# Output projection of a transformer tower: one float32 matmul pair replaced by six float16 matmuls on a split, placed one step later in the turn

### What does this kernel compute?

```python
h = _L0_tok_ref(x, ...)                                   # (16, 1024, 64)
h = h + _L0_attn_ref(_layernorm(h))                       # softmax(x x^T / 8) x, per sequence
h = h + _L0_ffn_ref(_layernorm(h), route_id, Wi, bi, Wr, br, Ws, bs, Wo, bo)

def _L0_ffn_ref(x, route_id, Wi, bi, Wr, br, Ws, bs, Wo, bo):
    h = relu(flat @ Wi.T + bi)                            # 64 -> 128
    for l in range(2):                                    # shared + routed expert + residual
        h = relu(shared + routed + h)                     # 128 -> 128
    out = h @ Wo.T + bo                                   # 128 -> 64: the output projection
```

### What was edited?

`h3`, the output of the second layer, is split by VectorE into `h3_hi` (float16, of h3/16) and `h3_lo` (float16, of what is left, unscaled). The weights are prepared once as three float16 parts: high and low of 1024 Wo, and 64 Wo for the low part of `h3`. The projection becomes three pairs of float16 matmuls that add up in `ps_c`, and ScalarE multiplies by 1/64 while it adds the bias. The projection moves behind the turn's last scores, the bias add behind the last exponentials, and the transposes into the next turn, behind its first scores. The last three sequences, behind the loop, keep the float32 projection for 13, 14 and 15.

```diff
--- before.py
+++ after.py
@@ -54,6 +54,8 @@
 PREP_PARTS = 25
 ENTRY = 4 * H + 2
 WI_SCALE = 64.0
+WO_SCALE = 64.0
+H3_SCALE = 16.0
 
 
 def tower(nc, x, w1, b1, ln_g, ln_b_col, w2, b2x2, route, wi_t, bi, experts, shared, wo_t, box2, row_mask, out):
@@ -89,6 +91,8 @@
         h2_hi = at("h2_hi", [P, T], F32R, 16 * T)
         h2_lo = at("h2_lo", [P, T], F32R, 20 * T)
         h3 = at("h3", [P, T], F32, 24 * T)
+        h3_hi = at("h3_hi", [P, T], F16, 28 * T)
+        h3_lo = at("h3_lo", [P, T], F16, 30 * T)
 
 
         ident = sb("ident", [P, P])
@@ -104,6 +108,7 @@
         wi_part = sb("wi_part", [P, 2, H], F16)
         bi_sb = sb("bi_sb", [P, 1])
         wo_sb = sb("wo_sb", [H, D])
+        wo_part = sb("wo_part", [H, 3, D], F16)
         bo_sb = sb("bo_sb", [P, 1])
         mask_sb = sb("mask_sb", [1, 2 * PARTS, ROWS])
         mask16 = sb("mask16", [1, 2 * PARTS, P], F16)
@@ -234,6 +239,8 @@
         s_h2 = sem("s_h2")
         s_l2 = sem("s_l2")
         s_h3 = sem("s_h3")
+        s_h3_hi = sem("s_h3_hi")
+        s_h3_lo = sem("s_h3_lo")
         s_wo = sem("s_wo")
         s_y = sem("s_y")
         s_ytt = sem("s_ytt")
@@ -643,6 +650,14 @@
                                   start=True, stop=True)
                 m.then_inc(s_wo, 1)
 
+            def outer_parts(b, bank):
+                wait(pe, s_h3_lo, b + 1)
+                for n, (t, x) in enumerate(((0, h3_hi), (1, h3_hi), (2, h3_lo))):
+                    for f in range(2):
+                        m = pe.matmul(bank[f * D:(f + 1) * D, :], wo_part[:, t, :], x[:, f * HALF:(f + 1) * HALF],
+                                      start=(n == 0), stop=(n == 2))
+                m.then_inc(s_wo, 1)
+
             def y_transposes(b, bank):
                 wait(pe, s_y, b + 1)
                 for j in range(NT // 2):
@@ -654,10 +669,12 @@
             def turn(i, q, has):
                 if has(0) and not (isinstance(i, int) and i == 0):
                     scores(i, q, 0)
+                if has(-4):
+                    y_transposes(i - 4, ps_c)
                 if has(-1):
                     context(i - 1, 1 - q, LATE)
                 if isinstance(i, int) and i == 2:
-                    pe.wait_ge(s_wi, 3)
+                    pe.wait_ge(s_wi, 6)
                     pe.wait_ge(s_load["ffn"], 16 * 5)
                 if has(-2):
                     inner(i - 2)
@@ -671,19 +688,18 @@
                 if has(0):
                     scores(i, q, 2)
                     context(i, q, EARLY)
-                if has(-3):
-                    wait(pe, s_ctxn, i)
-                    outer(i - 3, ps_c)
                 if has(0):
                     scores(i, q, 3)
                 if has(-3):
-                    y_transposes(i - 3, ps_c)
+                    wait(pe, s_ctxn, i)
+                    outer_parts(i - 3, ps_c)
                 if has(-2):
                     wait(pe, s_h3, 4 * (i - 2))
                     layer1(i - 2, q, (ps_a, ps_b))
 
             pipeline(pe, turn, *MAIN_LOOP)
             bank = [ps_s[:, s, f * HALF:(f + 1) * HALF] for s in range(2) for f in range(2)]
+            y_transposes(B - 4, ps_c)
             context(B1, Q1, LATE)
             inner(B2)
             ctx_transposes(B1)
@@ -804,12 +820,13 @@
                 relus(b, q, 0, h2, s_l1, s_h2_lo, NG, s_h2, banks)
 
             def relus2(b, q, banks):
-                relus(b, q, 1, h3, s_l2, s_wo, 1, s_h3, banks)
-
-            def add_bo(b, bank):
+                read = s_wo if isinstance(b, int) and b > B3 else s_h3_lo
+                relus(b, q, 1, h3, s_l2, read, 1, s_h3, banks)
+
+            def add_bo(b, bank, scale=1.0):
                 wait(act, s_wo, b + 1)
                 wait(act, s_ytt, b)
-                act.activation(y_t[:, :], bank, ACT.Identity, bias=bo_sb[:, :]).then_inc(s_y, 1)
+                act.activation(y_t[:, :], bank, ACT.Identity, bias=bo_sb[:, :], scale=scale).then_inc(s_y, 1)
 
             def turn(i, q, has):
                 if has(0):
@@ -826,10 +843,10 @@
                     relus2(i - 3, 1 - q, (ps_a, ps_b))
                 if has(0):
                     exps(i, q, 2)
-                if has(-3):
-                    add_bo(i - 3, ps_c[:, :])
                 if has(0):
                     exps(i, q, 3)
+                if has(-3):
+                    add_bo(i - 3, ps_c[:, :], 1.0 / WO_SCALE)
                 if has(-2):
                     relus1(i - 2, q, (ps_a, ps_b))
 
@@ -1016,6 +1033,11 @@
             dve.wait_ge(s_wi, 1)
             dve.scalar_tensor_tensor(wi_part[:, 1, :], wi_sb[:, :], WI_SCALE, wi_part[:, 0, :],
                                      ALU.mult, ALU.subtract).then_inc(s_wi, 2)
+            dve.tensor_scalar(wo_part[:, 0, :], wo_sb[:, :], WO_SCALE * H3_SCALE, None, ALU.mult).then_inc(s_wi, 1)
+            dve.tensor_scalar(wo_part[:, 2, :], wo_sb[:, :], WO_SCALE, None, ALU.mult).then_inc(s_wi, 1)
+            dve.wait_ge(s_wi, 5)
+            dve.scalar_tensor_tensor(wo_part[:, 1, :], wo_sb[:, :], WO_SCALE * H3_SCALE, wo_part[:, 0, :],
+                                     ALU.mult, ALU.subtract).then_inc(s_wi, 1)
 
             def high(b, g, n, src, hi, there, per, read, done):
 
@@ -1042,6 +1064,14 @@
 
             def low2(b, g, n):
                 rest(b, g, n, h2, h2_hi, h2_lo, s_h2_hi, s_h2_lo)
+
+            def split3(b):
+                wait(dve, s_h3, 4 * b + 4)
+                wait(dve, s_wo, b)
+                dve.tensor_scalar(h3_hi[:, :], h3[:, :], 1.0 / H3_SCALE, None, ALU.mult).then_inc(s_h3_hi, 1)
+                wait(dve, s_h3_hi, b + 1)
+                dve.scalar_tensor_tensor(h3_lo[:, :], h3_hi[:, :], -H3_SCALE, h3[:, :], ALU.mult, ALU.add)\
+                   .then_inc(s_h3_lo, 1)
 
             def result(b, q, bank, x_m):
 
@@ -1096,6 +1126,8 @@
                 if has(-2):
                     high1(i - 2, 2, 2)
                     low1(i - 2, 2, 2)
+                if has(-3):
+                    split3(i - 3)
                 if has(2):
                     squares(0, n1, i + 2, xsq)
                 if has(-1):
```

### What did one profiled run look like?

The page is one execution under the profiler, slowest core; times in us unless marked ns, Lnnn a source line. Parts: engine busy times, 40 slices in busy tenths (PEclk is TensorE's granted clock), DMA queues, the critical chain, the costliest instruction groups (busy, mean ns, idle before and its releaser), DMA issues.

```text
span 370.8 us, 7321 instructions
## 1 busy us (share of the span) xinstructions
PE 347.9 (94%) x2192; PEld 156.6 (42%) x2192; DVE 235.8 (64%) x421; ACT 255.3 (69%) x496; POOL 134.1 (36%) x152
## 2 busy tenths in 40 slices
PE   6869986979999999999999999999999999999894
PEld 3324431223444444444444444444444444444561
DVE  7939866175584848484848484848484846454671
ACT  1268855557778787878787878787877777774643
POOL 4202401046537171716161626262525253322510
PEclk9969998999999999999999999999999999999999
DMA  5400220023454464444434443435353444323422
GB/s 189 133 3 3 57 58 0 0 58 101 111 156 64 139 93 140 85 148 101 133 88 142 97 137 89 139 89 140 85 142 104 122 113 126 106 84 87 161 68 57
DMA packets 63963, 36.61 MB, mean 99 GB/s; under 512 B 52966, under 2 KB 53544, under 8 KB 63816
## 3 DMA queue, kind: packets, MB, share of 16 engines
q1 hardware_dynamic: 62196, 33.70, 35.3%
q0 software_dynamic: 192, 2.25, 1.6%
q10 hardware_dynamic: 1556, 0.43, 0.5%
HBM read 2.74 MB, written 4.46 MB: 19 GB/s over the span
## 4 chain that ended last, share of the span: by engine, by line
PE 83%; DVE 7%; ACT 4%; issue 3%; POOL 1%; DMA 0%; SPq 0%; DVEq 0%; ACTq 0%; POOLq 0%
PE ps_o L579 30%; PE ps_s L533 22%; PE ps_c L642 3%; PE ps_a L607 3%; PE ps_c L587 2%; PE ps_a L625 2%; PE ps_c L649 2%; PE ps_b L625 2%; PE ps_a L628 2%; PE ps_b L626 2%; PE ps_a L626 2%; PE ps_b L628 2%; ACT probs L776 2%; PE ps_o L562 2%; PE ps_c L499 1%
## 5 line engine op out<-in xcount | busy, mean ns | idle before, releaser
L776 ACT ACTIVATE probs<-ps_s 128x1024 f32<-128x1024 f32 x128 | 130.3, 1031 | 10.6 <-PE ps_s L533 9.4
L579 PE MATMUL ps_o<-probs,xn 128*64 128x512 f32 x512 | 117.4, 600 | 0.0
L533 PE MATMUL ps_s<-lo_hi,hi_lo 64*128 64x512 f16 x256 | 77.6, 382 | 7.8 <-ACT probs L776 7.7
L533 PE MATMUL ps_s<-hi_lo,lo_hi 64*128 64x512 f16 x256 | 76.7, 382 | 0.0
L1025 DVE CAST h_hi<-h 128x512 fp32r<-128x512 f32 x58 | 31.0, 534 | 51.6 <-ACT h L799 51.6
L579 PEld LDWEIGHTS ps_o<-probs,xn 128*64 128x64 f32 x512 | 34.0, 137 | 68.9 <-issue 62.5
L438 POOL TENSOR_TENSOR lnstat<-lnstat,minus_half 128x8 f32<-128x8 f32 x32 | 59.9, 1872 | 2.5
L444 POOL TENSOR_TENSOR hl<-xn,hl 128x512 f16<-128x512 f32 x16 | 19.6, 1222 | 87.8 <-DVE hl L989 87.8
L533 PE MATMUL ps_s<-lo_hi 64*128 64x512 f16 x128 | 48.6, 380 | 0.0
L533 PE MATMUL ps_s<-hi_lo 64*128 64x512 f16 x128 | 48.6, 380 | 0.0
L1030 DVE TENSOR_TENSOR h_lo<-h,h_hi 128x512 fp32r<-128x512 f32 x58 | 40.9, 705 | 5.9
(11 more groups left out here) (172 smaller groups left out, 627.2 us busy)
## 6 DMA issues: line engine op xcount, KB each, us to landing
wsel<-table SPq DMA_DIRECT2D x64, 257.0 KB, 2.3
lo_hi<-hi_lo SPq DMA_DIRECT2D x32, 128.0 KB, 2.3
out_h<-y_out SPq DMA_DIRECT2D x16, 256.0 KB, 2.7
stage<-in_experts POOLq DMA_DIRECT2D x1, 2064.0 KB, 8.1
hi_lo<-hl SPq DMA_TRANSPOSE x16, 3.2
yn_t<-hl SPq DMA_TRANSPOSE x15, 3.1
shared_sb<-in_shared POOLq DMA_DIRECT2D x1, 129.0 KB, 8.1
mlp_rows<-mr_part SPq DMA_DIRECT2D x1, 128.0 KB, 2.3
```

What stands on the lines that cost most here:

```text
L533: m = pe.matmul(ps_s[:, c % 2, f * HALF:(f + 1) * HALF], keys[f][:, c * P:(c + 1) * P], queries[f][:, f * HALF:(f + 1) * HALF], start=(n = ...
L579: m = pe.matmul(ps_o[f * D:(f + 1) * D, :], xn[:, q, c * D:(c + 1) * D], probs[:, c, f * HALF:(f + 1) * HALF], start=(c == 0), stop=(c == ...
L776: act.activation(probs[:, c, :], ps_s[:, c % 2, :], ACT.Exp, scale=float(D) ** -0.5, accum_out=denom[:, q, c:c + 1]).then_inc(s_exp, 1)
```

### How long did it take before?

| | before |
|---|---|
| median of 3 runs | 371.5 us (370.98 to 373.19) |
| profiled execution, own time | 372.77 us |
| its span | 370.8 us |
| TensorE matmul busy | 347.9 us (94%) |
| TensorE weight load busy | 156.6 us (42%) |
| ScalarE busy | 255.3 us (69%) |
| VectorE busy | 235.8 us (64%) |
| GpSimd busy | 134.1 us (36%) |
| mean granted TensorE clock | 0.984 of full |
| chain of waits that ended last | TensorE 83%, VectorE 7%, ScalarE 4% |

### What was predicted before the run?

TensorE was taken to bound the kernel: 13 turns saving 0.31 to 0.36 us each give 4.0 to 4.7 us, less some 0.3 us at the start, so 371.5 becomes 367.4 us, range 365.8 to 370.4.

### What happened to the run time?

The edit cost 0.69% of the run time.

The kernel became slower: 374.13 us (median of 20 runs, 372.57 to 376.03) against 372.07 us (20 runs of the kernel before, 369.26 to 373.31). The ratio is 1.0069, with a 95% interval of 1.0046 to 1.0092. The profiled execution took 374.28 us with a span of 372.0 us, against 372.77 and 370.8 us before.

What follows compares the result with a forecast made beforehand.

Steps and rivals of the forecast that it cites:

- the transposes "only move to another place": TensorE's four result transposes: float32/float16 changes as many as before or one fewer, which may add 0.05 us of saving.
- 0.65 us for three pairs of float16 matmuls: Projection on TensorE: three float16 pairs cost 0.65 us in place of 0.96, saving 0.31 us a turn.
- the 1.3 us that the prediction feared: Projection on TensorE: six float16 matmuls cost 1.3 us instead of 0.96 if their halves do not run side by side.
- its 376 us for this case: Float16 halves not side by side: 13 turns lose about 4.4 us, ending at 376; slower by over 1% given 0.13.
- TensorE bounds the turn: Steady turns: TensorE's records follow almost without a gap, about 18.3 us a turn, while the other engines wait.
- VectorE's two passes over the split: VectorE, 1024 columns: about 2.2 us added, ending near 224.9, before the scores end near 225.8; TensorE should not wait.
- ScalarE's bias add behind the last exponentials: On ScalarE, moved from where it waited 1.45 us: delays the next ReLUs by under 1 us, no matmul needing them at once.
- The small weight splits: At the kernel's start: three small weight splits cost some 0.3 us, taken off the saving.

### Why was the prediction wrong?

The prediction was 367.4 us, faster by 1.1%; the kernel measured 374.13 us against 372.07 us, slower by 0.7%.

**The main cause.** The change saves about 0.2 us a turn with the float16 matmuls and loses about 0.3 us a turn with the move (a turn is one step of the pipeline, in which each stage works on one sequence). TensorE, which bounds the turn, pays about 0.1 us when it goes from one tile shape (rows x columns of its array that a matmul uses) to another, and 0.18 us when the transposes are what it leaves. Before, the projection (tiles of 128 x 64) stood next to the context of the same shape, and the transposes (128 x 128) next to layer 1 of the same shape. The move put the projection between scores (64 x 128) and layer 1, and the transposes between scores and context: ten changes of shape a turn in place of eight. With the move alone, in float32, the kernel ran at 1.0115 of the time before (turn 18.65 us, before 18.32); with the float16 projection alone, in the old place, at 0.9949 (turn 18.13). Behind a change the weights for the first matmul are not loaded ahead: that load and the matmul begin together, where the load runs about 0.2 us ahead within the scores. The page "TensorEngine Tiling (Array Packing)" of the Trainium skill, under "Key Properties", says that a change of the tiling mode drains TensorE. The traces agree in so far as each change costs 0.09 to 0.18 us.

**The sum as it came out.** Projection 0.96 to 0.77 us, minus 0.19; first half of the context 3.484 to 3.587, plus 0.10; transposes 0.41 to 0.59, plus 0.18; layer 1 plus 0.02; transposes of the context minus 0.02. That is plus 0.09 us a turn, 1.1 us in 13 turns. The start adds 0.23 us. Together 1.3 us, and the spans of the two profiled executions differ by 1.2 us. The medians differ by 2.06 us; the rest, some 0.7 us, is not located in the traces. The profiled execution of the kernel before took 372.77 us, 0.7 us above its median, that of after 374.28 us, 0.15 us above its own. The granted clock of a whole execution differs from run to run, and the time with it: in 25 further runs the kernel before took 369.10 us at 0.998 of full and 373.72 us at 0.979. At the same granted clock the kernel after is still the slower one: at 0.993 it took 372.57 us, and the kernel before 370.07 to 370.55; at 0.984 it took 374.37 us, and the kernel before 372.82 to 373.36.

**The step that failed: the transposes "only move to another place".** The prediction counted changes between float32 and float16, found as many as before or one fewer, and gave that 0 to 0.05 us of gain. By type (scores and first feed-forward matmul are float16, after the change the projection too, the rest is float32) there are eight changes a turn before and after, and yet the turn grew; it is the tile shape that counts, not the type. In the kernel with the float16 projection in its old place, a float32 context is followed by a float16 projection of the same shape after 3.48 us, as before by the float32 one. From float16 scores to a float16 projection of another shape the last pair takes 0.30 us, and 0.21 us where the shape stays. Counted by shape, the move adds two changes, and costs about 0.3 us a turn (18.65 against 18.32 us with the move alone) where the prediction had no cost.

**The term that was mis-sized: 0.65 us for three pairs of float16 matmuls.** A pair costs 0.22 to 0.23 us as assumed, and the two halves do run side by side. So the 1.3 us that the prediction feared if they did not run so did not come; that its 376 us for this case lies near the measured 374.13 us is chance. But with the change of shape at its end the block takes 0.75 us in the old place and 0.77 us in the new one. The prediction set a bare 0.65 against 0.96 us that held such an end. The saving is 0.19 to 0.21 us a turn, not 0.31.

**What held.** TensorE bounds the turn before and after: from 105 to 345 us it is busy 239.96 of 240 us in both. VectorE's two passes over the split take 1.96 us, from 223.41 to 225.37, where 2.2 were forecast; they fit into its idle time (its longest wait in a turn is 3.66 us before, 2.62 after the change) and TensorE does not wait for them: the projection starts 1.36 us behind the split. ScalarE's bias add behind the last exponentials delays no matmul. The small weight splits cost 0.23 us at the start, 0.3 being forecast: TensorE reaches the first feed-forward matmul of turn 3 at 105.85 us against 105.62 before, and at 105.61 in the kernel with the move alone, which has no weight splits, and at 105.83 in the one with the float16 projection in the old place, which has them.

**The open part.** With the transposes put behind layer 1 and all else as after, the kernel ran at 1.0034 of the time before, with an interval of 0.9995 to 1.0073, which includes no change. The turn of 18.31 us shows one change of shape fewer as 0.10 us. The transposes stay at 0.59 us on average: scores of another shape follow them, and in most turns either ScalarE's bias add ends only 0.05 us ahead of them or the next scores begin 0.07 to 0.14 us late; in the three turns without either they take 0.53 us. The traces show where the time goes, but not whether it is the emptying of the array or the weight load that is not hidden which sets the 0.1 and the 0.18 us; no run separates these.

### What carries over to other kernels?

Where TensorE is busy without a gap, list the tile shape of each block of matmuls in order and count the changes before a block is moved. Keep blocks of one shape together; in this kernel the type made no difference where the shape stayed. A move can cost more on TensorE (here 0.33 us a turn) than cheaper matmuls give (0.19). When a block is replaced by a cheaper one, take its time from the first matmul to the first of the next block on both sides of the comparison, since that distance holds the change at its end.

### What did the runs show of the hardware that was not expected?

A change of tile shape costs TensorE about 0.1 us behind matmuls of 256 or 512 columns (context to scores 3.59 against 3.48 us to a block of its own shape; layer 1 to scores 1.62 against 1.52 us to transposes of its own shape). Behind four float32 transposes it costs 0.18 us (0.59 against 0.41 us). Entered from layer 1, in the turns where nothing comes late, the same four transposes take 0.53 us. A change from float32 to float16 at the same shape cost nothing that the trace shows (3.48 us for the context, whether a float32 or a float16 projection of its shape follows).
